# Waits carried by the instructions of VectorE, ScalarE and GpSimd in a two-layer block kernel

**Profile.** The page is one execution under the profiler, slowest core; times in us unless marked ns, Lnnn a source line. Parts: engine busy times, 40 slices in busy tenths (PEclk is TensorE's granted clock), DMA queues, the critical chain, the costliest instruction groups (busy, mean ns, idle before and its releaser), DMA issues.

```text
span 132.5 us, 3638 instructions; the slowest of 8 cores (131.0 to 132.5 us)
## 1 busy us (share of the span) xinstructions
PE 118.0 (89%) x1007; PEld 86.3 (65%) x1014; DVE 107.4 (81%) x267; ACT 80.6 (61%) x164; POOL 31.4 (24%) x59
## 2 busy tenths in 40 slices
PE   4997999779699999999999995899599988899990
PEld 1342454245249568999984884757397877899990
DVE  4569999999979999986993997099489899965742
ACT  1400579985869543735587448732979858676720
POOL 4804350000500002201301004005200483244530
PEclk9999999999999999999999999999999999999999
DMA  2996989845000000004003106100420000000022
GB/s 67 204 305 230 230 191 264 208 151 157 9 0 0 5 0 2 5 0 77 7 0 48 33 0 58 28 0 0 45 35 0 0 5 2 2 5 0 0 79 79
DMA packets 5298, 8.39 MB, mean 63 GB/s; under 512 B 544, under 2 KB 3616, under 8 KB 5280
## 3 DMA queue, kind: packets, MB, share of 16 engines
q1 hardware_dynamic: 3648, 6.59, 17.4%
q0 software_dynamic: 1632, 1.57, 9.1%
HBM read 9.21 MB, written 0.52 MB: 73 GB/s over the span
## 4 chain that ended last, share of the span: by engine, by line
PE 42%; issue 18%; DVE 18%; ACT 8%; DMA 5%; POOL 4%; DVEq 2%; SPq 1%; ACTq 0%; POOLq 0%; another core or an unknown queue 0%
PE bank L1201 31%; PE bank L1237 7%; DMA xr<-L_attn_x 5%; DVE mask L826 5%; POOL ln_rs L372 2%; PE bank L1219 2%; DVE th_lo L932 1%; DVE g_tx L851 1%; PE bank L1364 1%; ACT q_s L514 1%; DVE ln_st L797 1%; POOL ln_nr L377 1%; DVE xr L790 1%; DVE q_a L887 1%; PE bank L1255 1%
## 5 line engine op out<-in xcount | busy, mean ns | idle before, releaser
L1237 PE MATMUL bank<-mask,table 128*32 128x512 bf16 (+1 forms) x432 | 25.2, 369 | 2.7 <-DVE mask L826 1.5
L826 DVE TENSOR_SCALAR mask<-idx,entry 128x2048 bf16<-128x2048 int16 (+1 forms) x36 | 24.5, 715 | 2.6 <-DMA idx<-gu_idx 2.5
L372 POOL TENSOR_TENSOR ln_rs<-ln_ve,minus_half 128x2 f32<-128x2 f32 x8 | 8.2, 1024 | 51.1 <-DVE ln_ve L805 51.1
L1237 PEld LDWEIGHTS bank<-mask,table 128*32 128x32 bf16 x432 | 10.2, 96 | 15.2 <-issue 8.3
L1201 PE MATMUL bank<-n_hi,tw 128*128 128x256 f32 x64 | 16.4, 293 | 2.7 <-DVE n_lo L817 1.7
L1201 PE MATMUL bank<-n_lo,tw 128*128 128x256 f32 x64 | 15.8, 282 | 0.0
L1201 PEld LDWEIGHTS bank<-n_hi,tw 128*128 128x128 f32 x64 | 12.2, 190 | 4.6 <-issue 4.6
L1201 PE MATMUL bank<-n_hi,fw_hi 128*128 128x256 f32 x44 | 13.3, 303 | 0.2 <-issue 0.2
L383 POOL TENSOR_TENSOR t_acc<-t_acc,t_sq 128x256 f32<-128x256 f32 x12 | 9.2, 770 | 17.1 <-ACT t_sq L559 16.6
L1201 PE MATMUL bank<-n_hi,fw_lo 128*128 128x256 f32 x44 | 12.4, 282 | 0.0
L1201 PE MATMUL bank<-n_lo,fw_hi 128*128 128x256 f32 x44 | 12.4, 282 | 0.0
(11 more groups left out here) (132 smaller groups left out, 287.8 us busy)
## 6 DMA issues: line engine op xcount, KB each, us to landing
idx<-gu_idx SPq DMA_DIRECT2D x4, 512.0 KB, 7.8
idx<-dn_idx SPq DMA_DIRECT2D x3, 512.0 KB, 4.6
q_b<-w_gu POOLq DMA_DIRECT2D x4, 256.0 KB, 5.8
idx<-gr_idx SPq DMA_DIRECT2D x2, 384.0 KB, 6.5
xr<-L_attn_x SPq DMA_DIRECT2D x2, 256.0 KB, 7.7
q_b<-w_pr POOLq DMA_DIRECT2D x2, 256.0 KB, 4.5
out<-xr SPq DMA_DIRECT2D x4, 128.0 KB, 1.8
qkw<-L_attn_Wq SPq DMA_DIRECT2D x1, 256.0 KB, 4.2
```

Of the source, the lines that this page charges most:

```text
L372: g.tensor_tensor(rs[k][:, tiles(b)], ve[k][:, tiles(b)], minus_half[:], ALU.pow).then_inc(ln_rs[k], 1)
L826: v.tensor_scalar(mask[n % MR][:, :, 0:w], idx[l % IR][:, 0:4 * w].rearrange("p (j w) -> p j w", w=w), entry[:, e:e + 1], None, ALU.is_equ ...
L1237: last = mm(lookup_bank(l)[j * QUAD:(j + 1) * QUAD, :], table[:, e, k, :], mask[n % MR][:, j, 0:w], start=(e, k) == (0, 0), stop=(e, k) == ...
```

**Timings so far.**

| | before |
|---|---|
| time, median of 3 runs | 133.56 us |
| profiled execution's span, slowest core (core 6) | 132.5 us |
| spans of the 8 cores | 131.0 to 132.5 us |
| TensorE busy, matmuls | 118.0 us (89%), 1007 |
| VectorE busy | 107.4 us (81%), 267 |
| ScalarE busy | 80.6 us (61%), 164 |
| GpSimd busy | 31.4 us (24%), 59 |
| granted TensorE clock | 1.000 on core 6 |
| idle of GpSimd ahead of ln_rs, ended by ln_ve of VectorE | 51.1 us, 8 times |
| idle of ScalarE ahead of xn, ended by ln_nr of GpSimd | 11.6 us, 5 times |

**Reference program.**

```python
# 1: gated linear recurrence (block-diagonal gates, 16 heads of 16)
gate_x = sigmoid(block_diagonal_linear(x, ig_w, ig_b))
gate_a = sigmoid(block_diagonal_linear(x, ag_w, ag_b))
log_a = -8.0 * gate_a * softplus(a_param)
a = exp(log_a)
normalized_x = x * gate_x * sqrt(1.0 - exp(2.0 * log_a))   # multiplier 1 at the first step
h_t = a_t * h_{t-1} + normalized_x_t                        # along the sequence
# 2: FFN whose weights are looked up in a table of 16: w = lut[idx], inner width 688
out = lookup_linear(silu(lookup_linear(x, gate_idx)) * lookup_linear(x, up_idx), down_idx)
# 3: attention across the 256 channels: scores = qT @ kT.T / sqrt(8), softmax, times vT, then Wo
# 4: FFN with ternary weights (groups of 64, scale = mean |w|, in bf16), inner width 1024
h = silu(gate) * up
out = rms_norm(h) @ ternary_quant(w_proj).T
```

**Modification.** Each operation of VectorE, ScalarE and GpSimd gets one of its waits attached (`._wait_ge(...)` on the instruction). Where there are several, the others stay separate instructions ahead of it. Waits that an earlier wait on the same engine already covers are left out, or are made the first time only. No operation, shape, buffer or order of operations changes. The same pattern goes through some 60 helpers; typical ones:

```diff
             def ln_pow(k, b):
-                pool.wait_ge(con, 1)
-                pool.wait_ge(ln_ve[k], b + 1)
-                g.tensor_tensor(rs[k][:, tiles(b)], ve[k][:, tiles(b)], minus_half[:], ALU.pow).then_inc(ln_rs[k], 1)
+                if (k, b) == (1, 0):
+                    pool.wait_ge(con, 1)
+                g.tensor_tensor(rs[k][:, tiles(b)], ve[k][:, tiles(b)], minus_half[:], ALU.pow)._wait_ge(ln_ve[k], b + 1).then_inc(ln_rs[k], 1)
...
             def ln_copy(k, b):
-                act.wait_ge(ln_t[k], ST * (b + 1))
                 if k == 2:
                     act.wait_ge(g_gx, b + 1)
-                if k == 3:
-                    act.wait_ge(f_z[b], NF)
-                if k == 4:
-                    act.wait_ge(qk_z, ST * (b + 1))
-                    act.wait_ge(v_z, b + 1)
                 dst = n_f if k % 2 else n_hi
-                s.activation(dst[:, :, seq(b)], halves(bank[LN_BANK[k][b]]), ACT.Copy).then_inc(ln_n[k], 1)
+                s.activation(dst[:, :, seq(b)], halves(bank[LN_BANK[k][b]]), ACT.Copy)._wait_ge(ln_t[k], ST * (b + 1)).then_inc(ln_n[k], 1)
...
             def t_silu(m, b):
-                act.wait_ge(t_z[b], m + 1)
                 if m >= TR:
+                    act.wait_ge(t_s2[b], m - TR + 1)
                     act.wait_ge(t_lo[b], m - TR + 1)
-                    act.wait_ge(t_s2[b], m - TR + 1)
-                s.activation(t_sh[b][m % TR][:], bank[T_BANK[b][m % 2]][:, 0:SEQ], ACT.Silu).then_inc(t_s[b], 1)
+                s.activation(t_sh[b][m % TR][:], bank[T_BANK[b][m % 2]][:, 0:SEQ], ACT.Silu)._wait_ge(t_z[b], m + 1).then_inc(t_s[b], 1)
...
             def ln_mean(k, t):
-                dve.wait_ge(ln_st[k], t + 1)
-                v.bn_aggr(mv[k][:, t, :], st[k][:, t, :]).then_inc(ln_mv[k], 1)
+                v.bn_aggr(mv[k][:, t, :], st[k][:, t, :])._wait_ge(ln_st[k], t + 1).then_inc(ln_mv[k], 1)
...
             def masks(l, e):
-                dve.wait_ge(ent_in, 1)
-                dve.wait_ge(idx_in[l], 16)
                 w = lookup_width(l)
                 n = GROUPS * l + e
+                if n == 0:
+                    dve.wait_ge(ent_in, 1)
+                if e == 0:
+                    dve.wait_ge(idx_in[l], 16)
+                ins = v.tensor_scalar(mask[n % MR][:, :, 0:w], idx[l % IR][:, 0:4 * w].rearrange("p (j w) -> p j w", w=w),
+                                      entry[:, e:e + 1], None, ALU.is_equal)
                 if n >= MR:
-                    dve.wait_ge(mk_used, n - MR + 1)
-                v.tensor_scalar(mask[n % MR][:, :, 0:w], idx[l % IR][:, 0:4 * w].rearrange("p (j w) -> p j w", w=w),
-                                entry[:, e:e + 1], None, ALU.is_equal).then_inc(mk_ok, 1)
+                    ins._wait_ge(mk_used, n - MR + 1)
+                ins.then_inc(mk_ok, 1)
...
             def t_low(m, b):
-                dve.wait_ge(t_hi[b], m + 1)
-                v.tensor_tensor(th_lo[:, m, seq(b)], t_sh[b][m % TR][:], f32(th_hi[:, m, seq(b)]), ALU.subtract).then_inc(t_lo[b], 1)
+                v.tensor_tensor(th_lo[:, m, seq(b)], t_sh[b][m % TR][:], f32(th_hi[:, m, seq(b)]), ALU.subtract)._wait_ge(t_hi[b], m + 1).then_inc(t_lo[b], 1)
```

More of the change, by code:

```diff
@@ L314, in load_ternary @@
                 i = q % 2
-                if q < 2:
+                if q == 0:
                     pool.wait_ge(idx_in[IR - 1], 16)
-                else:
+                if q >= 2:
                     pool.wait_ge(q_add, q - 1)
@@ L330, in spread_rows @@
                 g.memset(spread[:], 0.0).then_inc(con0, 1)
-                pool.wait_ge(con0, 1)
                 for a in range(4):
+                    before, count = (ent_ok, a) if a else (con0, 1)
                     g.affine_select(out=spread[:], in_=spread[:], compare_op=ALU.not_equal, fill=1.0, base=-a * QUAD,
-                                    pattern=[[-1, QUAD]], channel_multiplier=1).then_inc(ent_ok, 1)
-                    pool.wait_ge(ent_ok, a + 1)
+                                    pattern=[[-1, QUAD]], channel_multiplier=1)._wait_ge(before, count).then_inc(ent_ok, 1)
             def identity():
@@ L369, in ln_pow @@
             def ln_pow(k, b):
-                pool.wait_ge(con, 1)
-                pool.wait_ge(ln_ve[k], b + 1)
-                g.tensor_tensor(rs[k][:, tiles(b)], ve[k][:, tiles(b)], minus_half[:], ALU.pow).then_inc(ln_rs[k], 1)
+                if (k, b) == (1, 0):
+                    pool.wait_ge(con, 1)
+                g.tensor_tensor(rs[k][:, tiles(b)], ve[k][:, tiles(b)], minus_half[:], ALU.pow)._wait_ge(ln_ve[k], b + 1).then_inc(ln_rs[k], 1)
             def ln_shift(k, b):
                 t = b * ST + 1
-                pool.wait_ge(ln_rs[k], b + 1)
-                g.tensor_scalar(nr[k][:, t:t + 1], mv[k][:, t, 0:1], rs[k][:, t:t + 1], -1.0, ALU.mult, ALU.mult).then_inc(ln_nr[k], 1)
+                g.tensor_scalar(nr[k][:, t:t + 1], mv[k][:, t, 0:1], rs[k][:, t:t + 1], -1.0, ALU.mult, ALU.mult)._wait_ge(ln_rs[k], b + 1).then_inc(ln_nr[k], 1)
             def t_sum_up(m, b):
-                pool.wait_ge(t_s2[b], m + 1)
                 if m > 1:
                     pool.wait_ge(t_ac[b], m - 1)
-                g.tensor_tensor(t_acc[b][:], t_acc[b][:], t_sq[b][m % 2][:], ALU.add).then_inc(t_ac[b], 1)
+                g.tensor_tensor(t_acc[b][:], t_acc[b][:], t_sq[b][m % 2][:], ALU.add)._wait_ge(t_s2[b], m + 1).then_inc(t_ac[b], 1)
             def t_pow(b):
-                pool.wait_ge(t_var, b + 1)
-                g.tensor_tensor(t_ri[:, tiles(b)], t_ms[:, tiles(b)], minus_half[:], ALU.pow).then_inc(t_rin, 1)
+                g.tensor_tensor(t_ri[:, tiles(b)], t_ms[:, tiles(b)], minus_half[:], ALU.pow)._wait_ge(t_var, b + 1).then_inc(t_rin, 1)
             spread_rows()
@@ L436, in softplus @@
                 if n == 0:
[L437 to L438 removed]
+                    s.activation(sp[:, 1, :], decay_p, ACT.Abs)._wait_ge(gate_in, 16).then_inc(sp_a, 1)
                 elif n == 1:
[L440 to L444 removed]
+                    s.activation(sp[:, 2, :], sp[:, 1, :], ACT.Exp, scale=-1.0)._wait_ge(sp_a, 1).then_inc(sp_a, 1)
+                else:
+                    s.activation(sp[:, 4, :], sp[:, 2, :], ACT.Ln, bias=1.0)._wait_ge(sp_a, 2).then_inc(sp_a, 1)
@@ L466, in lookup_high @@
             def lookup_high(l):
-                act.wait_ge(mk_used, GROUPS * (l + 1))
-                s.activation(lookup_dst(l, fw_hi, fd_hi), lookup_bank(l), ACT.Copy).then_inc(lk_hi, 1)
+                s.activation(lookup_dst(l, fw_hi, fd_hi), lookup_bank(l), ACT.Copy)._wait_ge(mk_used, GROUPS * (l + 1)).then_inc(lk_hi, 1)
             def gate_tanh(n, f, b):
-                act.wait_ge(bh, 1)
-                act.wait_ge(g_z[n], b + 1)
+                if (n, f, b) == (1, 0, 0):
+                    act.wait_ge(bh, 1)
@@ L482, in decay_square @@
             def decay_square(f, b):
-                act.wait_ge(sp_d, 9)
-                act.wait_ge(g_t[1], KT * b + f + 1)
+                if (f, b) == (0, 0):
+                    act.wait_ge(sp_d, 9)
                 s.activation(g_m[b][:, f, 1:SEQ], g_ta[b][:, f, 1:SEQ], ACT.Exp, scale=decay_2[:, f:f + 1],
-                             bias=decay_2[:, f:f + 1]).then_inc(g_dsq, 1)
+                             bias=decay_2[:, f:f + 1])._wait_ge(g_t[1], KT * b + f + 1).then_inc(g_dsq, 1)
@@ L488, in multiplier @@
             def multiplier(b):
-                act.wait_ge(qtr, 1)
-                act.wait_ge(g_min, b + 1)
-                s.activation(g_m[b][:, :, 1:SEQ], g_m[b][:, :, 1:SEQ], ACT.Sqrt, scale=-0.25, bias=quarter[:]).then_inc(g_root, 1)
+                if b == 0:
+                    act.wait_ge(qtr, 1)
+                s.activation(g_m[b][:, :, 1:SEQ], g_m[b][:, :, 1:SEQ], ACT.Sqrt, scale=-0.25, bias=quarter[:])._wait_ge(g_min, b + 1).then_inc(g_root, 1)
             def f_silu(m, b):
                 r = f_rows(m)
-                act.wait_ge(f_z[b], m + 1)
@@ L505, in ternary_abs @@
             def ternary_abs(q):
                 i = q % 2
-                act.wait_ge(q_in[i], 16 * (q // 2 + 1))
-                s.activation(q_a[i][:], q_b[i][:], ACT.Abs).then_inc(q_abs, 1)
+                s.activation(q_a[i][:], q_b[i][:], ACT.Abs)._wait_ge(q_in[i], 16 * (q // 2 + 1)).then_inc(q_abs, 1)
             def ternary_mean(q, j):
-                act.wait_ge(q_z, 2 * q + j + 1)
-                if q >= 2:
+                if q >= 2 and j == 0:
                     act.wait_ge(q_sgn, q - 1)
-                s.activation(q_s[q % 2][:, j * LC:(j + 1) * LC], bank[TERN_BANK][:], ACT.Copy, scale=0.5 / GROUP).then_inc(q_mean, 1)
+                s.activation(q_s[q % 2][:, j * LC:(j + 1) * LC], bank[TERN_BANK][:], ACT.Copy,
+                             scale=0.5 / GROUP)._wait_ge(q_z, 2 * q + j + 1).then_inc(q_mean, 1)
@@ L516, in ternary_out @@
             def ternary_out(q):
-                act.wait_ge(q_add, q + 1)
                 if q < QGU:
@@ L522, in ternary_out @@
```

(100 more changed lines are left out.)

74 lines of the change are left out of this document (24 added, 50 removed).

**Forecast.** Three engines were taken to share the limit where the change acts, TensorE alone the last 14 us. 35 handoffs x 0.05 = 1.75 us saved: 133.56 - 1.75 = 131.8 us, range 130.0 to 133.5 us.

**Outcome.** The edit saved 3.0% of the run time.

The changed kernel takes 129.82 us (median of 6 runs, 129.41 to 130.28) against 133.65 us for the kernel before in the same comparison: a ratio of 0.9698, 95% interval 0.9678 to 0.9718, or 3.8 us less. The time lies just under the predicted range, and the saving is over twice the 1.75 us that were predicted.

The account below looks back on a forecast made before the run.

Parts of the forecast that it names:

- The rival reading: On VectorE, ScalarE and GpSimd, instruction count sets the time: some 470 added waits bring back 3.3 us, 133.1 us; no chance given.
- Most separate waits are hidden and cost nothing: On VectorE, ScalarE and GpSimd, most waits hide behind the running instruction: next VectorE instruction begins at 61.04, before 61.12 us.
- Some 35 late handoffs on the chain: Between 9 and 115 us (LayerNorm, ternary, silu-multiply-high-low chains), an estimated 35 waits are reached before their release.
- the chain is nearly all TensorE only from 115 us on: Before about 115 us three engines share the limit; over the whole chain TensorE has 42%, VectorE 18%.
- Issue, gaps of about 24 us in which nothing was waited for: Over the whole chain, gaps in which nothing visible was waited for make 18%, about 24 of 132.5 us.
- 0.05 us each: From ln_ve's end to ln_rs on GpSimd, 0.13 us, the separate wait and its step are roughly half: 0.05 us per handoff.
- The last 14 us, bound by TensorE, give nothing: At the kernel's end, TensorE's waits are untouched, so no time is saved; one piece alone is 4.54 us.
- An operation that carries a wait may lose the overlap of 0.08 us: At some 60 VectorE chain steps, 4.8 us lost less 1.75 saved gives 136.6 us; chance of slower 0.10.

**Why the prediction had the direction right and the size wrong.**

**The main cause.** The change is faster by 3.8 us (133.65 to 129.82 us, ratio 0.9698) because an operation that carries its wait starts 34 ns after a late release on VectorE, where the one behind a separate wait started 104 ns after it, or 173 ns with two separate waits; on ScalarE 37 ns stand against 97, 152 and 207 ns with one, two and three waits. On the chain that ended last, the times from release to start add up to 3.1 to 4.2 us before and 0.7 to 1.1 us after (ranges, as the chain forks at near ties). An added wait that is already met, in front of every operation, left the changed kernel where it was (129.46 us after 129.82), and moved the kernel before from 133.89 to 137.26 us, where the wait falls between the release and the operation. So it is the place of the wait that costs. The rival reading, that each instruction which the sequencers handle costs, is refuted.

**"Most separate waits are hidden and cost nothing": right.** The 465 additional ones cost the changed kernel nothing.

**"Some 35 late handoffs on the chain": a guess that no run settles.** Followed back through the trace before, the chain holds 21 to 32 of them. The reading that the chain is nearly all TensorE only from 115 us on was wrong: it lies inside TensorE's work, but for 0.17 us, from 48.17 to 71.09 us as well, as in

```profile
55.34 6.94 PE bank L1201 x54
62.31 3.82 PE bank L1201 x30
```

so all the handoffs lie outside that stretch.

**"Issue, gaps of about 24 us in which nothing was waited for": misread, and not in the sum.** Of these 24 us, 19 lie inside operations that the same engine was running (one half microsecond, 73.02 to 73.52 us, inside one of VectorE from 72.91 to 73.60 us), and the changed kernel with 465 waits added shows 19% of "issue" at 129.46 us. The share does not tell what can be gained.

**"0.05 us each": wrong, and this is the step that failed.** I read one handoff to GpSimd, 0.13 us, and took less than half of it as the wait's own. The runs show this in its place. On VectorE the saving for one wait is 104 - 34 = 70 ns, on GpSimd 149 - 83 = 66 ns. Where two or three waits stood behind one another it is 139 to 170 ns (173 - 34 and 207 - 37); I had priced every handoff as if it had one. And the mean over the chain is 0.13 to 0.15 us before (4.2 / 32, 3.1 / 21) and 0.04 us after, so that a handoff saved about 0.1 us, twice what I took. With 21 to 32 handoffs that is an estimate of 2.1 to 3.2 us of the 3.8 us measured, where I had 35 x 0.05 = 1.75 us. Comparing one kernel's gaps with the best gap possible would have needed a carried wait in the trace before, which it had not got on these engines. But the number of waits ahead of an operation was there to be read: the chain before shows two records of an engine's sequencer in a row, 0.06 us apart, ahead of VectorE's xn (107.61 and 107.67 us) and at other steps.

**What the prediction did not price.** Some operations have their releases already and still come late, as I read it because a separate wait reached late takes away the sequencer's lead over its engine. Before, 14 operations of VectorE between 8 and 125 us started late in this way, by 1.7 us in all; after, 3, by 0.3 us. How much of these 1.4 us lay on the chain was not measured; they can cover what the handoffs leave of the 3.8 us. The timeline of VectorE shows it where several short operations follow one another. Before:

```profile
79.62 0.75 DVE L797 BATCH_NORM_STATS2 ln_st<-xr 128x6 f32<-128x256 f32 x2
80.28 0.37 DVE L801 BATCH_NORM_AGGREGATE ln_mv<-ln_st 128x2 f32<-128x6 f32 x2
80.92 0.17 DVE L919 RECIPROCAL sc_rd<-sc_den 128x2 f32<-128x2 f32 x1 [0.27 <-issue]
81.03 0.17 DVE L805 TENSOR_SCALAR ln_ve<-ln_mv 128x2 f32<-128x2 f32 x1
81.20 0.62 DVE L923 TENSOR_SCALAR p_n<-p_e,sc_rd 128x256 f32<-128x256 f32 x2
```

and after:

```profile
76.91 0.43 DVE L766 BATCH_NORM_STATS2 ln_st<-xr 128x6 f32<-128x256 f32 x1
77.26 0.41 DVE L762 BATCH_NORM_STATS2 ln_st<-xr 128x6 f32<-128x256 f32 x1
77.58 0.30 DVE L769 BATCH_NORM_AGGREGATE ln_mv<-ln_st 128x2 f32<-128x6 f32 x2
77.80 0.15 DVE L877 RECIPROCAL sc_rd<-sc_den 128x2 f32<-128x2 f32 x1
77.92 0.17 DVE L772 TENSOR_SCALAR ln_ve<-ln_mv 128x2 f32<-128x2 f32 x1
78.00 0.61 DVE L880 TENSOR_SCALAR p_n<-p_e,sc_rd 128x256 f32<-128x256 f32 x2
```

From the first statistics to p_n it is 1.58 us before and 1.09 us after, with the same six operations of the same lengths ahead of it; "0.27 <-issue" is idle time in which nothing was waited for.

**"The last 14 us, bound by TensorE, give nothing": wrong by a little.** From the start of TensorE's first column sum to the start of its last matmul it is 14.0 us before and 13.5 us after on core 3. In the kernel before TensorE paused twice there, for 0.11 and 0.13 us, and after there is no pause of over 0.05 us; what ended the two pauses the trace does not tell. Most of the gain came earlier: on core 3 TensorE is ahead of the kernel before by 0.7 us at 30 us, 1.3 us at 36 us, 1.8 us at 65 us, 2.9 us at 82 us and 3.8 us at 114 us.

**"An operation that carries a wait may lose the overlap of 0.08 us": did not happen.** VectorE's operations that carry a wait begin 0.08 us before the end of the one ahead where their release is past (58.84 + 0.68 = 59.52 us, the next at 59.44).

**The two parts of the change.** With the waits carried but the repeated ones kept the kernel took 130.07 us (ratio 0.9721), with the repeated ones left out and all others separate 132.06 us (ratio 0.9896, 0.983 to 0.9961). The first part does nearly all of it. Where waits are carried, leaving out the repeats adds 0.25 us by the medians (130.07 and 129.82 us), which lies inside the intervals and may be nothing. Of the gain from carrying, two thirds to three quarters is VectorE's and the rest ScalarE's and GpSimd's (carried on VectorE alone the kernel took 0.9732 of the time before, on the other two alone 0.9810); that the other two count at all is only just clear of the intervals. Why leaving out the repeats alone gave 1.4 us and not the 0.6 us that the waits behind late ones add up to stays open: whether it came by the missing waits or by the new order (the late one last) was not separated.

**What to carry to other kernels.**

Count, on the chain, the waits that are reached before their release, and for each the separate waits between release and operation: each of these was 0.055 to 0.07 us here, and with the wait carried 0.03 to 0.04 us were left on VectorE and ScalarE. Do not go by the share of "issue". Attach the wait that comes last in time and put the others ahead of it; waits that are met early may stay, 465 of them cost nothing there. In this kernel, whose chain changes engine some twenty to thirty times, it was worth 3% without touching the work; its last 14 us, inside one engine's work, gave only 0.5 us. How much another kernel gains was not tested.

**What the runs showed of the hardware.**

- 465 more waits for the sequencers of three engines cost nothing when they stand ahead of a carried wait (129.46 us, against 129.82 without them), and 3.4 us when they stand behind a separate one (137.26 against 133.89 us).
- An operation that carries a wait on the operation right ahead of it on VectorE starts 34 ns behind its end, and one whose release is past starts 80 ns before that end: a true dependency on the neighbour still costs about 0.11 us. Behind a separate wait it was 0.18 us (104 ns behind the end). The Trainium skill says in "VectorE: DVE Perf Modes", section "The DRAIN you can't avoid", that a semaphore after each of eight VectorE copies added nothing to their time. The two traces here show a cost for a wait on the neighbour, and the measurement decides.
- GpSimd needs 83 ns from VectorE's release to its start with the wait carried, against 33 to 37 ns on VectorE and ScalarE.
